# Probabilities and values in rounded pieces in four attention passes, and a state-space entry with three banks

**Profile.** The page is one execution under the profiler, slowest core; times in us unless marked ns, Lnnn a source line. Parts: engine busy times, 40 slices in busy tenths (PEclk is TensorE's granted clock), DMA queues, the critical chain, the costliest instruction groups (busy, mean ns, idle before and its releaser), DMA issues.

```text
span 1212.5 us, 17046 instructions
## 1 busy us (share of the span) xinstructions
PE 1159.4 (96%) x5910; PEld 849.8 (70%) x5910; DVE 748.2 (62%) x1380; ACT 605.2 (50%) x1221; POOL 444.9 (37%) x359
## 2 busy tenths in 40 slices
PE   7999999999999889999999999999999888999998
PEld 6966767876664456896777678767864577887874
DVE  5376585367677573456545754664567667787883
ACT  5364473345555473236333533453345358887872
POOL 0054473335556000006232432343255126565560
PEclk9999999999999999999999999999999989999998
DMA  8012022021016652210202120220017368888810
GB/s 289 1 35 79 6 91 70 1 70 62 18 36 214 210 209 88 70 43 29 70 1 71 35 70 9 81 68 18 9 35 287 128 214 311 291 297 300 289 67 9
DMA packets 73184, 129.72 MB, mean 107 GB/s; under 512 B 6264, under 2 KB 17019, under 8 KB 72844
## 3 DMA queue, kind: packets, MB, share of 16 engines
q1 hardware_dynamic: 73100, 128.63, 31.6%
HBM read 128.29 MB, written 0.33 MB: 106 GB/s over the span
## 4 chain that ended last, share of the span: by engine, by line
PE 87%; DVE 6%; ACT 3%; issue 2%; DMA 1%; POOL 0%; SPq 0%; POOLq 0%; DVEq 0%; ACTq 0%
PE banks L759 18%; PE banks L493 13%; PE banks L494 13%; PE banks L495 12%; PE banks L778 5%; PE banks L688 4%; PE banks L1569 4%; PE banks L1629 4%; PE banks L1609 2%; PE banks L1594 1%; PE banks L1595 1%; PE banks L1599 1%; DVE s_conv L1862 1%; PE banks L1369 1%; PE banks L1386 1%
## 5 line engine op out<-in xcount | busy, mean ns | idle before, releaser
L1023 POOL TENSOR_TENSOR total<-total,scores 128x512 f32<-128x512 f32 x239 | 311.0, 1301 | 259.5 <-ACT scores L850 246.8
L948 DVE TENSOR_TENSOR top<-top,banks 128x512 f32<-128x512 f32 x248 | 170.3, 687 | 221.6 <-ACT scores L845 219.5
L845 ACT ACTIVATE scores<-banks 128x512 f32<-128x512 f32 x264 | 157.3, 596 | 270.6 <-PE banks L495 268.5
L759 PE MATMUL banks<-scores,values 128*128 128x512 f32 x528 | 264.2, 593 | 2.6 <-ACT scores L850 2.6
L850 ACT ACTIVATE scores<-scores 128x512 f32<-128x512 f32 x264 | 165.0, 629 | 65.1 <-DVE scores L964 62.4
L964 DVE TENSOR_TENSOR scores<-scores,banks 128x512 f32<-128x512 f32 x264 | 176.2, 679 | 1.5 <-PE banks L747 1.5
L493 PE MATMUL banks<-q_hi,k_hi 128*128 128x512 f32 x264 | 164.5, 623 | 1.9 <-DVE q_lo L863 1.2
L759 PEld LDWEIGHTS banks<-scores,values 128*128 128x128 f32 x528 | 99.3, 189 | 45.3 <-issue 16.0
L493 PE MATMUL banks<-wv_hi,ctx_hi 128*128 128x256 f32 x392 | 122.6, 313 | 1.9 <-DVE x L1003 1.9
L1806 POOL TENSOR_TENSOR gate_lo<-s_w,gate_hi 128x512 fp32r<-128x512 f32 x64 | 93.4, 1493 | 68.0 <-ACT gate_hi L1749 68.0
L495 PE MATMUL banks<-wv_hi,ctx_lo 128*128 128x256 f32 x392 | 110.7, 282 | 0.0
(11 more groups left out here) (272 smaller groups left out, 1912.5 us busy)
## 6 DMA issues: line engine op xcount, KB each, us to landing
s_w<-s_in SPq DMA_DIRECT2D x36, 1024.0 KB, 5.6
ring<-Wq SPq DMA_DIRECT2D x64, 256.0 KB, 4.4
ring<-Wo SPq DMA_DIRECT2D x64, 256.0 KB, 2.8
s_w<-s_out SPq DMA_DIRECT2D x16, 1024.0 KB, 5.6
m_wo<-m_wo SPq DMA_DIRECT2D x8, 1024.0 KB, 7.5
s_acum<-acum_rows SPq DMA_DIRECT2D x16, 512.0 KB, 5.9
e_w<-e_w SPq DMA_DIRECT2D x6, 1024.0 KB, 11.0
ring<-Wk SPq DMA_DIRECT2D x12, 256.0 KB, 4.0
```

The source lines that it names most:

```text
L759: pe.matmul(banks[:, OUT_BANKS[g % 2], :], values[:, tile, kv * P:(kv + 1) * P], scores[:, u % SLOTS, :], start=(tile == 0), stop=(tile == ...
L845: nc.scalar.activation(scores[:, u % SLOTS, :], banks[:, u % SCORE_BANKS, :], ACT.Copy).then_inc(self.sem("s_kept"), 1)
L948: ins = nc.vector.tensor_tensor(top[:], top[:], s, ALU.max)
L1023: ins = nc.gpsimd.tensor_tensor(total[:], total[:], s, ALU.add)
```

**Old kernel.**

- time, median of 3 runs: 1213.19 us (1211.42 to 1215.55)
- time of the profiled execution: 1214.25 us
- span of that execution in the trace: 1212.5 us
- PE busy: 1159.4 us (96%)
- DVE busy: 748.2 us (62%)
- ACT busy: 605.2 us (50%)
- POOL busy: 444.9 us (37%)
- PE on the chain that ended last: 87%
- PV, line 759 of the profile, on that chain: 18%

**Task.**

```python
# cross-attention: 32 query heads, 4 key-value heads in layer 0, 8 in layer 1; 2048 context rows
# (layer 0 appends the 128 latents to the keys and values)
scores = einsum('bqhgd,bkhd->bhgqk', q, k) * scale
attn = softmax(scores)
out = einsum('bhgqk,bkhd->bqhgd', attn, v) @ Wo
# state-space block
proj = x @ in_proj_w.T                      # gate, hBC (B, C and hs), dt
hBC = silu(causal_conv4(hBC) + conv_b)      # per channel, 4 taps
dt = clip(softplus(dt + dt_bias), 0, 100)
A_cum = cumsum(dt * -exp(A_log))            # over the tokens, per head (128 heads)
L = exp(segsum(dt * A))                     # lower triangle
Y = einsum(C, B, L, hs * dt) + hs * D       # per head
out = rmsnorm_groups(Y * silu(gate)) * norm_w @ out_proj_w.T
```

**Modification.** In pass 3 of layer 0 and passes 1, 3 and 5 of layer 1 (`ROUNDED`), PV is no longer one fp32 matmul: ACT copies each tile of probabilities to a rounded piece (HI), POOL writes the rest over the probabilities (LO), and PE runs three fp32r passes over values and probabilities in such pieces, one tile later in the plan. The values are split ahead, in the pass before: ACT and POOL make their pieces in four or five chunks (VHI, VLO).

In the state-space entry the first projection of B goes ahead of the one of dt; the first four projections rotate over PSUM banks 7, 3 and 4, and over three buffers for the convolution; the arithmetic of the step sizes moves from DVE to POOL, except the reciprocal, and to ACT (positive part, D); the products of B and C go to banks 1 and 2 instead of 5 and 6, so that the first gate projection and the first transposition of heads no longer wait for them to be read; the first half of the gate weights is split ahead of the first convolution; two more weight loads are issued ahead of the store of the cumulative sums; the sums' sign is turned in ACT's copy. The tables that share semaphores are left out here, as is the new order of small loads.

```diff
         h = g + 1
         ahead = h < GROUPS
+        rounded = g in ROUNDED[layer]
         new_keys = ahead and h % per_kv == 0
...
             if scored:
                 plan += [("KEEP", h, k)]
+            if rounded and i < tiles:
+                plan += [("HI", g, i)]
+            if h in ROUNDED[layer] and i % 3 == 2 and i // 3 < chunks:
+                plan += [("VHI", h, i // 3), ("VLO", h, i // 3)]
...
                 plan += [("TOTAL", g)]
             if scored:
                 plan += [("MAX", h, k)]
+            if rounded and 2 <= i <= tiles + 1:
+                plan += [("PV", g, i - 2)]
             if 1 <= i <= tiles:
                 plan += [("SUM", g, i - 1)] if ahead or i <= POOL_TILES else []
-                plan += [("PV", g, i - 1)]
+                plan += [("LO", g, i - 1)] if rounded else [("PV", g, i - 1)]
             if g and 1 <= i <= 4:
                 plan += [("WO", g - 1, i - 1)] if i > 2 else []
                 plan += [("XADD", g - 1, i - 1)]
...
+ROUNDED = ((3,), (1, 3, 5))
...
+        p_lo = place("p_lo", [P, SLOTS, 512], F32R, at=scores_base)
+        v_hi = place("v_hi", [P, 17, P], F32R, at=attn_base + 17 * 256 * 4)
+        v_lo = place("v_lo", [P, 17, P], F32R, at=attn_base + 17 * 384 * 4)
+        p_hi0 = place("p_hi0", [P, 4, P], F32R, at=pt_base)
+        p_hi1 = place("p_hi1", [P, 4, P], F32R, at=wk_base - 2048)
+        p_hi2 = place("p_hi2", [P, 4, P], F32R, at=norm_base)
...
+            def rounded_slot(self, u):
+
+                if self.layer == 0:
+                    return (p_hi0, p_hi1, p_hi2)[u % 3][:]
+                return (p_hi0, ctx_hi[:, :, CTX:KMAX], ctx_lo[:, :, CTX:KMAX])[u % 3][:]
+
+            def value_tiles(self, j):
+                return slice(4 * j, min(4 * j + 4, self.tiles))
...
                     elif kind == "PV":
                         g, tile = e[1:]
                         u = self.unit(e)
+                        if g in ROUNDED[self.layer]:
+                            pe.wait_ge(self.sem("lo"), t.at("lo"))
+                            if tile == 0 and g > 1:
+                                pe.wait_ge(self.sem("held"), self.before.get("held", 0) + g - 1)
+                            hi = self.rounded_slot(u)
+                            lo = p_lo[:, u % SLOTS, :].rearrange("p (h n) -> p h n", h=4)
+                            three_passes(pe, banks[:, OUT_BANKS[g % 2], :].rearrange("p (h n) -> p h n", h=4),
+                                         [(v_hi[:, tile, :], v_lo[:, tile, :], hi, lo)], start=(tile == 0),
+                                         stop=(tile == self.tiles - 1)).then_inc(self.sem("pv"), 1)
+                            return
                         pe.wait_ge(self.sem("exps"), self.before.get("exps", 0) + u + 1)
                         if g % self.per_pair == 0 and tile % 2 == 0:
                             pe.wait_ge(self.sem("v_out"), value_done[tile // 2])
...
+                    elif kind == "HI":
+                        u = self.unit(e)
+                        act.wait_ge(self.sem("exps"), self.before.get("exps", 0) + u + 1)
+                        if u >= 3:
+                            act.wait_ge(self.sem("pv"), self.before.get("pv", 0) + u - 2)
+                        nc.scalar.activation(self.rounded_slot(u), scores[:, u % SLOTS, :].rearrange(
+                            "p (h n) -> p h n", h=4), ACT.Copy).then_inc(self.sem("hi"), 1)
+                    elif kind == "VHI":
+                        act.wait_ge(self.sem("v_out"), t.at("v_out"))
+                        act.wait_ge(self.sem("pv"), self.before.get("pv", 0) + (e[1] - 1) * self.tiles)
+                        k = self.value_tiles(e[2])
+                        nc.scalar.activation(v_hi[:, k, :], values[:, k, P:2 * P], ACT.Copy
+                                             ).then_inc(self.sem("hi"), 1)
...
+                    elif e[0] == "LO":
+                        u = self.unit(e)
+                        pool.wait_ge(self.sem("hi"), t.at("hi"))
+                        nc.gpsimd.tensor_tensor(p_lo[:, u % SLOTS, :].rearrange("p (h n) -> p h n", h=4),
+                                                scores[:, u % SLOTS, :].rearrange("p (h n) -> p h n", h=4),
+                                                self.rounded_slot(u).bitcast(F32), ALU.subtract
+                                                ).then_inc(self.sem("lo"), 1)
+                    elif e[0] == "VLO":
+                        pool.wait_ge(self.sem("hi"), t.at("hi"))
+                        k = self.value_tiles(e[2])
+                        nc.gpsimd.tensor_tensor(v_lo[:, k, :], values[:, k, P:2 * P], v_hi[:, k, :].bitcast(F32),
+                                                ALU.subtract).then_inc(self.sem("lo"), 1)
...
-        s_items = [("dt", 0)] + [("B", m) for m in range(4)] + [("C", 0), ("C", 1), ("G", 0)]
+        s_items = [("B", 0), ("dt", 0)] + [("B", m) for m in range(1, 4)] + [("C", 0), ("C", 1), ("G", 0)]
         for i in range(N_BLOCK + 1):
             s_items += [e for e in (("C", i + 2), ("O", i - 1), ("G", i + 1)) if 0 <= e[1] < N_BLOCK]
         s_item = {e: n for n, e in enumerate(s_items)}
...
-            load(NSLOT)
-            load(NSLOT + 1)
+            for n in range(NSLOT, NSLOT + 4):
+                load(n)
             sp.wait_ge(*reach("s_acumT_ready", 1))
             sp.dma_start(acum_rows, s_acumT[:]).then_inc(sem("s_acum_out"), 16)
             sp.wait_ge(*reach("s_acum_out", 16))
             for b in range(3):
                 spread(b)
             ffn_sync(sp)
-            n = NSLOT + 2
+            n = NSLOT + 4
...
+            def step_rows():
+                w = weights(("dt", 0))
+                for c in range(DC):
+                    mm = pe.matmul(banks[:, 0, 0:P], xlnT[:, c, :], w[:, c, 0:P], start=(c == 0), stop=False)
+                mm.then_inc(sem("s_used"), 1)
+                pe.wait_ge(*reach("s_rows_in", 48))
+                pe.matmul(banks[:, 0, 0:P], ones[0:1, :], s_row[0:1, 0:P], start=False, stop=True)
+                pe.matmul(banks[:, 0, P:3 * P], ones[0:1, :], s_row[0:1, P:3 * P], start=True,
+                          stop=True).then_inc(sem("s_dt_full"), 1)
 
             def conv_proj(m):
 
                 w = weights(("B", m) if m < 4 else ("C", m - 4))
-                if m >= 2:
-                    pe.wait_ge(*reach("s_conv_done", m - 1))
+                if m >= 3:
+                    pe.wait_ge(*reach("s_conv_done", m - 2 if m < 6 else m - 1))
                 for t in range(4):
                     for c in range(DC):
-                        mm = pe.matmul(banks[:, 3 + m % 2, t * P:(t + 1) * P], w[:, c, t * P:(t + 1) * P],
+                        mm = pe.matmul(banks[:, conv_bank(m), t * P:(t + 1) * P], w[:, c, t * P:(t + 1) * P],
                                        xlnT[:, c, :], start=(c == 0), stop=(c == 3))
                 mm.then_inc(sem("s_used"), 1)
 
                 if b:
...
                 if b:
                     pe.wait_ge(*reach("s_hs_ready", b))
                     pe.wait_ge(*reach("s_xch_ready", b))
-                else:
-                    pe.wait_ge(*reach("s_cb_ready", 2))
                 for t in range(4):
                     mm = pe.transpose(banks[:, 5, t * P:(t + 1) * P], s_chan[:, b % 2, t, :], ident)
                 mm.then_inc(sem("s_hs_full"), 1)
                 if b:
                     pe.wait_ge(*reach("s_gate_ready", b))
                 else:
-                    pe.wait_ge(*reach("s_cb_ready", 2))
                     pe.wait_ge(*reach("s_xT_lo", 1))
                 pe.wait_ge(*reach("gate_hi", 2 * b + 2))
                 for c in range(DC):
...
+            step_rows()
+            conv_proj(1)
+            conv_proj(2)
             pe.wait_ge(*reach("s_dA_ready", 1))
             pe.matmul(banks[:, 1, 0:P], s_dt[:, 2, :], upto, start=True, stop=True).then_inc(sem("s_acumT_full"), 1)
-            conv_proj(1)
+            conv_proj(3)
             pe.wait_ge(*reach("s_acumT_ready", 1))
             pe.transpose(banks[:, 2, 0:P], s_acumT[:], ident).then_inc(sem("s_acum_full"), 1)
-            for m in range(2, 6):
-                conv_proj(m)
+            conv_proj(4)
+            conv_proj(5)
+            pe.wait_ge(*reach("s_acum_ready", 1))
             pe.wait_ge(*reach("s_conv_act", 4))
             for q in range(2):
                 for g in range(4 * q, 4 * q + 4):
-                    mm = pe.matmul(banks[:, 5 + q, (g % 4) * P:(g % 4 + 1) * P], s_bT[:, g, :], s_cT[:, g, :],
+                    mm = pe.matmul(banks[:, 1 + q, (g % 4) * P:(g % 4 + 1) * P], s_bT[:, g, :], s_cT[:, g, :],
                                    start=True, stop=True)
                 mm.then_inc(sem("s_cb_full"), 1)
             gate_proj(0)
                     heads_turned(i + 1)
                     gate_proj(i + 1)
 
+        def conv_bank(m):
+
+            return (7, 3, 4, 7)[m] if m < 4 else 3 + m % 2
+
```

(135 more changed lines are left out.)

4 lines of the change are left out of this document (2 added, 2 removed).

**Forecast.** The prediction took PE as setting the pace in the four attention passes, and PE with DVE's taps and waits in the entry: 1213.2 - 10 - 9.5 = 1193.7 us, 8 in 10 between 1188.5 and 1200.

**Effect.** Slower: a run takes 0.73% more time than it did.

| | before | after |
|---|---|---|
| time, median | 1213.88 us (5 runs, 1211.42 to 1216.09) | 1222.97 us (5 runs, 1221.55 to 1224.83) |
| ratio to before, 95% interval | | 1.0073 (1.0053 to 1.0092) |
| span in the trace | 1212.5 us | 1221.4 us |

A forecast was written before the change was run, and what follows sets the result against it.

The forecast's parts named there:

- 10 us gained in four attention passes: Four rounded attention passes: 11 us less PE work over 65 tiles, minus 1 us for later first PVs.
- 9.5 us in the state-space entry: State-space entry: 6 us from a third bank, 2 from earlier taps, some 3 from dropped waits, minus 1.5 for POOL's chain.
- three rounded passes take 0.69 instead of 0.86 us a tile: PV in the rounded passes: three fp32r passes at 0.23 us replace one fp32 PV, 0.17 us less per tile.
- PE goes on setting the pace of these passes: Four changed attention passes: PE busy 62.70 of 63.20 us; POOL at 45 of 63 us and ACT's added 10 us fit.
- only 1 us goes off for the later first product: Rounded passes: the later first PV of each pass takes 1 us off the 11 us gain.
- about 25 us were to be added: POOL in the attention passes: 16 more subtractions and four chunks at about 1.25 us, some 25 us.
- The slow case: Four passes: POOL takes twice the assumed time, 6 us each, entry gains nothing, about 1226 us; chance of slower 0.03.
- the 11 us of PE's gain: Four rounded passes: 0.17 us less PE time for each of 17 + 48 = 65 tiles, 11 us in all.
- DVE's first taps: Entry: first taps start about 2 us earlier, as the step-size chain is off DVE.
- The four distances between taps: Entry: a third bank lets DVE run on, about 4.1 instead of 5.66 us in some four rounds, 6 us gained.
- From the last taps to the first head products: Entry: dropping the waits for the read products of B and C gives some 3 us before the first head products.
- POOL's longer chain: Entry: POOL's longer chain of small dependent operations delays the cumulative sums; 1.5 us taken off the gain.

The follow-up runs named there:

- both edits of order: The whole change, with POOL's subtraction waiting for its own tile's copy and each values subtraction two iterations behind its copy: 1195.63 us, ratio 0.9855 to before.

**Why the prediction was wrong.**

Forecast was 1193.7 us, from 10 us gained in four attention passes and 9.5 us in the state-space entry. Measured were 1222.97 us against 1213.88. The main cause is a wait placed one count too late: POOL's subtraction, which makes the second piece of a tile of probabilities, waits for ACT's rounded copy of the next tile. That copy stands on ACT behind a copy of scores that PE has yet to make. In each rounded pass of layer 1 PE then waits four times 1.2 us for POOL. With that single wait moved to the tile's own copy, and nothing else changed, the kernel took 1200.38 us, 22.6 us less, and such a pass 66.64 instead of 72.49 us.

Point by point:

- That three rounded passes take 0.69 instead of 0.86 us a tile was right. In after the three passes of one tile start at 613.26, 613.49 and 613.71 and the next matmul at 613.94, 0.68 us. The Trainium skill has true fp32 as four passes (FP8 and Floating Point Precision, "TensorE Precision Notes"), and for one matmul of 512 columns it gives 512 / 2.4 + 2.5 = 216 ns as the isolated gap and about 131 ns in a stream (TensorE: Matmul & The Clock Gate, "Back-to-back issue gap"). With the isolated gap an fp32 matmul takes, as an estimate, 0.86 us; the trace agrees with 0.86 us. The fp32r passes step by 0.23 us in a full stream, near the isolated figure and not the 131 ns. PE's work in a rounded pass of layer 1 fell by 1.5 us in the whole change and by 2.8 us with the wait moved, where 16 x 0.17 = 2.7 was forecast.
- That PE goes on setting the pace of these passes, since POOL's added work fits, so that only 1 us goes off for the later first product, is the step that failed. The amount of work was right: about 25 us were to be added, and 16 subtractions of 1.3 us added 20.3 (40.3 us in a pass of 72.5; the chunks of values fall into the pass before). But room over a pass says nothing about when each piece comes: PE stood idle for 6.4 us of it, 4.8 of them waiting for POOL. The sum had no term for what a subtraction waits for, though the diff showed it: in the plan ACT's copy of a tile (HI) stands ahead of POOL's subtraction of the tile before (LO), which waits for the running count. The four passes lost 14.5 us instead of gaining 10.
- Pass 2 of layer 0, an ordinary pass that only splits the values for the next, was left out of the sum. It lost 7.94 us, because POOL's subtraction stood directly behind ACT's copy, ahead of sums for which ACT's copies of scores wait. With each subtraction put two iterations later, alone, the pass took 37.86 instead of 43.38 us and the kernel 1217.69 us. The passes of layer 1 that do the same lost nothing, 45.11 against 45.07 us in pass 2. By the code a copy of scores there waits for a sum two tiles older (16 tiles in 17 slots, and one more iteration of distance for the keys); that this is why was read, not tried.
- The slow case was that POOL takes twice the assumed time and sets the pace. POOL was indeed what PE waited for, but not by its speed: a subtraction took 1.3 us, as assumed. The 1226 us of that case also do not follow from its terms: four passes at 6 us each and no gain in the entry are 1213.2 + 24 = 1237 us, unless the 11 us of PE's gain are kept.
- The entry was to gain 9.5 us. With no pass rounded the kernel took 1197.82 us, 16.1 us below before, of which 12.3 us lie in the entry, ahead of the first head products. The terms: DVE's first taps came 2.6 us sooner after the entry's start (2 forecast). The four distances between taps together fell from 22.3 to 18.2 us, 4.1 us where 6 were forecast: the middle ones were 4.1 and 3.9 us, as forecast, but the first was 5.45, with 1.17 us of waiting for ACT's first tap, and the last 4.7, with a copy and two products of silu in it. From the last taps to the first head products it took 9.6 instead of 15.3 us, 5.6 less where 3 were forecast. Of these 5.6 us some 1.6 are the clock of the trace of before: the products of B and C took PE 3.5 us there, at a granted clock of 0.57, and 1.95 in after at 1.00. And POOL's longer chain, for which 1.5 us were taken off, did not make PE wait. So two gains were put too small, one was put too large and one loss did not come, and the 9.5 us were short by 2.8.
- Even with the wait moved, a rounded pass of layer 1 gains 1.80 and not 2.7 us: early in the pass PE waits 1.5 instead of 0.5 us for DVE's addition to x (probably since the first values' product, one iteration later, no longer fills that time; this was not tried).

**What to carry to other kernels.**

Where all engines follow one plan and wait on running counts, a new item changes what the count means for every wait behind it: for each new wait write down which instruction releases it and what stands ahead of that on its queue, before adding up busy times. With the same work, one wait moved back by one count made 22.6 us here. A stage that hands work from ACT to POOL and back needs distance in the plan between the two halves: two iterations of it made 5.3 us. And before rounding pays, the gain on the busiest engine (0.17 us a tile) must be larger than the slips at each pass's start and in the pass that prepares the pieces: here the bad order cost 27.3 us, and with both edits of order rounding was worth 4.9 us by the passes of one trace and 2.2 us by medians whose intervals overlap, where 10 were forecast.

**What the runs showed of the hardware.**

- TensorE's clock fell to its lower level (1.2 instead of 2.4 GHz) in different places from trace to trace, also where the code is the same. Three places show it.

  In the trace of before it fell in the last attention pass, near 922.8 us, after small matmuls between waits of about 1 us; the same pass ran at 1.00 in all five traces of changed kernels. First before, then the kernel with no pass rounded (windows: stretch, length, busy time of PE, PEld, DVE, ACT and POOL, granted clock, DMA share, GB/s):

```profile
919.49:942.08 22.59, 20.41 (x48) 8.82 (x48) 17.02 (x28) 10.33 (x19) 14.88 (x12) 0.92 0.67 245
```

```profile
920.72:941.61 20.89, 18.71 (x48) 8.16 (x48) 15.93 (x26) 10.32 (x19) 14.83 (x12) 1.00 0.73 270
```

  Between the attention of layer 0 and the first pass of layer 1 it was the other way round: 184.8 us in before, at 1.00, and 187.3 us in after, at 0.98, with a fall near 464 us after small matmuls between waits. The kernel with only the subtractions of the values put later, which rounds as well, took 184.8 us there, at 1.00.

  In the last stage, around the routing and the final product, a window of before has a mean granted clock of 0.57, again after small matmuls between waits. In the kernel with no pass rounded the same stage ran at 1.00 (first before, then that kernel):

```profile
1198.00:1210.00 12.00, 10.97 (x41) 8.08 (x40) 3.35 (x10) 2.06 (x6) 0.00 (x0) 0.57 0.04 12
```

```profile
1186.30:1194.50 8.20, 6.48 (x41) 4.98 (x40) 3.58 (x10) 1.95 (x6) 0.00 (x0) 1.00 0.05 16
```

  The same 41 matmul records take PE 10.97 against 6.48 us. Behind the first head products before takes 213.6 us and the five traces with the changed entry 209.6 to 209.9. With the 1.7 us of the last pass, and against 1.7 us that its start took longer, this is why the kernel with no pass rounded gained 16.1 us in its time and 12.3 in its entry. It is not the one trace of before alone: its 13 runs have mean clocks of 0.989 to 0.993, and the four runs of the kernel with no pass rounded 0.994 to 0.997. The one of these at 0.994 took 1201.80 us, against 1209.85 to 1212.26 in the runs of before at 0.993, 8 to 10 us less. Why the changed kernels mostly get the higher clock stays open.
- A subtraction of 128x512 on POOL took 1.3 us beside PE, ACT and DVE at work, the same as its sums, and PE's passes of 512 columns kept their distance of 0.23 us.
- The chain of eleven small operations of 128x128 on POOL in the entry of the changed kernel took 0.3 to 0.5 us each, 984.55 to 991.55 with the wait for DVE's reciprocal, and PE did not wait for it: it took the result at 991.10, straight behind the projections that had run since 983.73.
